# Loads of the keys' first part issued after the position values, and SyncE's loop written out

**Profile.** One profiled execution on the slowest core, in us unless ns is written; L12 is line 12 of the kernel. 1 busy time (PEld: TensorE's weight loads), 2 busy tenths in 40 slices (PEclk: granted clock), 3 DMA queues, 4 the chain that ended last, 5 costly groups with the idle time before them and its releaser, 6 DMA issues. The chain is left out here.

```text
span 1789.1 us, 54459 instructions
## 1 busy us (share of the span) xinstructions
PE 1428.0 (80%) x20654; PEld 1187.0 (66%) x20655; DVE 1215.3 (68%) x3797; ACT 772.2 (43%) x1433; POOL 437.5 (24%) x453
## 2 busy tenths in 40 slices
PE   5998998389999915887878777777778569999998
PEld 3777777388998914676767666656667456666665
DVE  4777777546666634787868786877776666666665
ACT  3555555233333313444445444544444334554443
POOL 1355454730000033333333333332410000000000
PEclk8999999589999957788888887988898769999999
DMA  2222221362222256555555454555552033333333
GB/s 84 72 73 75 78 70 45 106 78 68 68 70 67 59 108 116 102 110 96 101 93 102 95 104 95 99 100 93 99 90 45 2 106 123 113 106 106 107 121 104
DMA packets 145526, 158.78 MB, mean 89 GB/s; under 512 B 16500, under 2 KB 99444, under 8 KB 145224
## 3 DMA queue, kind: packets, MB, share of 16 engines
q1 hardware_dynamic: 127656, 132.89, 32.6%
q0 software_dynamic: 9248, 19.25, 4.8%
q10 hardware_dynamic: 8448, 4.20, 0.8%
HBM read 112.80 MB, written 43.45 MB: 87 GB/s over the span
## 5 line engine op out<-in xcount | busy, mean ns | idle before, releaser
L2048 PE MATMUL d_bank<-d_prod,d_w_f 128*128 128x512 f32 x320 | 164.8, 598 | 0.0
L1426 DVE TENSOR_TENSOR c_att<-c_bank,c_pos 32x64 f32<-32x64 f32 x512 | 127.9, 250 | 45.5 <-PE c_bank L1616 23.1
L1535 PEld LDWEIGHTS c_bank<-c_q_ops,c_k_ops 96*128 96x128 bf16 x4096 | 127.4, 99 | 28.4 <-issue 18.0
L971 PE MATMUL e_bank<-w_w,e_hT 128*128 x1152 | 142.8, 278 | 0.2 <-DVE e_hT L928 0.2
L928 DVE TENSOR_SCALAR e_hT<-e_bank,w_b 128x256 f32<-128x256 f32 x288 | 119.4, 477 | 33.0 <-PE e_bank L48 33.0
L1836 ACT ACTIVATE d_hid<-d_bank 128x512 f32<-128x512 f32 x160 | 93.9, 596 | 108.5 <-PE d_bank L48 106.6
L971 PEld LDWEIGHTS e_bank<-w_w,e_hT 128*128 128x128 f32 x1152 | 137.5, 195 | 0.4 <-issue 0.4
L46 PE MATMUL d_bank<-d_xT_h,d_w_h 128*128 128x512 f32 x192 | 137.6, 717 | 0.0
L1269 ACT ACTIVATE c_sc<-c_bank 128x512 f32<-128x512 f32 x128 | 76.3, 596 | 136.6 <-PE c_bank L1544 136.1
L1204 POOL DMA_INDIRECT c_y<-y_slots,c_slot_i x128 | 124.4, 972 | 43.2 <-issue 41.5
L350 POOL DMA_INDIRECT x_slots<-a_xr,a_slot_i x128 | 125.6, 981 | 36.7 <-issue 34.8
(11 more groups left out here) (343 smaller groups left out, 3655.9 us busy)
## 6 DMA issues: line engine op xcount, KB each, us to landing
d_gate_rows<-d_gate_parts SPq DMA_DIRECT2D x128, 256.0 KB, 5.6
c_k_ops<-c_k_parts SPq DMA_DIRECT2D x96, 256.0 KB
c_q_ops<-c_q_parts SPq DMA_DIRECT2D x96, 128.0 KB, 3.6
e_xs<-x_slots SPq DMA_DIRECT2D x72, 128.0 KB, 2.1
y_slots<-e_y SPq DMA_DIRECT2D x72, 128.0 KB, 1.8
c_k_parts<-c_k_p SPq DMA_DIRECT2D x16, 512.0 KB
a_ctx_f<-in_ctxT SPq DMA_DIRECT2D x16, 256.0 KB, 2.8
x<-in_x SPq DMA_DIRECT2D x16, 256.0 KB, 3.0
```

Source lines behind the costliest of these rows:

```text
L971: ins = pe.matmul(ps_y[1 - par][:, half * D:(half + 1) * D], hT[:, 1 - par, c, half * P:(half + 1) * P], w2[:, bass.ds(e * (FC * D) + c * ...
L1426: ins = dve.tensor_tensor(att[k * SQ:(k + 1) * SQ, bs, t], out[:, k // 2, :, t], pos[u * SQ:(u + 1) * SQ, :, k, bs].rearrange("p t b -> p ...
L1535: pe.matmul(out[:, b // 2, h, :, b % 2], k_ops[:, par, h, bb * 2 * S:(bb + 1) * 2 * S], q_ops[:, par, h, bb // 2, t0:t0 + QT, bb % 2], sta ...
L2048: pe.matmul(ps_out[par][:], w_f[:, at:at + D], prod[:, b, :], start=u == 0, stop=u == UNITS - 1).then_inc(m["prod_free"], 1)
```

**Old kernel.**

- median of 3 runs: 1793.85 us
- profiled execution, its own time: 1791.14 us
- its span: 1789.1 us
- TensorE matmul busy: 1428.0 us (80%)
- VectorE busy: 1215.3 us (68%)
- ScalarE busy: 772.2 us (43%)
- GpSimd busy: 437.5 us (24%)
- L1604 matmuls (position values): 4096, 50.0 us busy, 63.3 us idle before them
- granted TensorE clock, mean: 0.896

**Reference program.**

```python
# x, ctx: (128, 64, 128); 16 heads of 8
def _L1_xattn_ref(query, key, value, pos_k, pos_v, mask, Wq, bq, Wk, bk, Wv, bv, Wo, bo):
    q = proj(query, Wq, bq)
    k = proj(key, Wk, bk)
    v = proj(value, Wv, bv)
    A = jnp.einsum('bhtd,bhsd->bhts', q, k)
    Brel = jnp.einsum('bhtd,tsd->bhts', q, pos_k)
    scores = (A + Brel) / math.sqrt(DK)
    scores = jnp.where(m, neg, scores)
    attn = jax.nn.softmax(scores, axis=-1)
    attn = jnp.where(m, 0.0, attn)
    x = jnp.einsum('bhts,bhsd->bhtd', attn, v)
    x = x + jnp.einsum('bhts,tsd->bhtd', attn, pos_v)
    return x @ Wo.T + bo

x = x + _L1_xattn_ref(_layernorm(x), ctx_1024, ctx_1024, ...)
```

**Patch.** SyncE, before it issues the three loads of the keys' first part (i == 1, j == 0) for slot n, also waits on the semaphore that TensorE raises when the position values are done. It does so from n = 2 on; the value n - 1 is reached when the position values computed in slot n - 1 are done. SyncE's slots are no longer run through `slots` (first slot, a loop of two slots in its body, the last three) but written out as a Python loop over all 16, so the waits are on constants.

```diff
@@ -1170,6 +1170,8 @@
                             some = slice(parts.start, parts.stop)
                             sp.dma_start(store[some].rearrange("i p n -> p i n"), x[:, some, :]).then_inc(stored, 16)
                             sp.wait_ge(stored, 16 * (2 * n + j + 1))
+                            if i == 1 and j == 0 and since(n, 2):
+                                sp.wait_ge(m["pos_done"], n - 1)
                             for t, term in enumerate(TERMS):
                                 if term[i] in parts:
                                     to = (q_ops[t * DP:(t + 1) * DP, par, :, :, :, :].rearrange("k h b t c -> k h (b t c)"),
@@ -1187,7 +1189,8 @@
                     load_inputs(s + 1, 1 - par)
                     spread(s + 1, 1 - par)
 
-                slots(sp, body, lambda: None)
+                for s in range(NS):
+                    body(s, s % 2, s == 0, s == NS - 1)
```

**Estimate beforehand.** The prediction saw no single full engine, only a TensorE stall ahead of the position values to be gained. It summed 1793.9 - 17 (stall) + 8 (later loads) to about 1785 us, range 1770 to 1801 us.

**After the run.** Slower: a run takes 1.1% more time than it did.

The kernel became slower: 1814.69 us as the median of 4 runs (1807.81 to 1816.42), against 1793.55 us for the kernel before in 4 runs. The ratio is 1.0113, with a 95% interval of 1.0085 to 1.0141. The profiled execution has a span of 1812.4 us, 23.3 us more than before, at a mean granted clock of 0.895 (0.896 before).

A forecast was written before the change was run, and what follows sets the result against it.

The forecast's parts named there:

- TensorE's stall inside the position values comes in part from the loads: Ahead of the position values TensorE idles 63.2 us in 22 gaps, read as instructions arriving late behind three 256 KB loads.
- the stall would vanish: With loads issued after the position values, these end at 1008.1 in place of 1011.5 in the slot shown, without the 3.39 us stop.
- most of the stall is off the path, with 1.2 us a slot to be gained: Transposes after the position values need VectorE's c_xn, so a slot gains 0.8 us, 1.2 us as the mean, 17 us over 14.
- the loads would be moved back by 2.4 us: In SyncE's chain the keys' loads go out at 1008.1 instead of 1005.7, and all stores and loads behind them shift.
- a quarter of the shift would be lost (0.6 of 2.4 us): At the next slot's first scores, 0.6 us of the shift is a mean loss, 8 us in all.
- the way to the other side: All 2.4 us reaches the first scores in nearly every slot, gain only 0.8 us: 22 us more, 1816 us; slower 0.23.
- writing SyncE out costs nothing: SyncE's slots written out instead of looped: cost taken as nothing in the sum.

**Why the prediction was wrong.**

The forecast was a gain of 9 us, and the kernel lost 21 us (1793.55 to 1814.69 us). The main cause is that the new wait holds back the whole serial chain of stores and loads on SyncE that brings the next slot's keys and queries, and TensorE waits for its end: its idle time ahead of a slot's first scores rose from 21.8 to 79.9 us. With SyncE written out but without the wait the kernel took 1795.58 us, a ratio of 1.0024 to the kernel before against 1.0113 with the wait, so the wait makes about four fifths of the loss. With the same wait but the keys' second store issued ahead of it, so that it no longer queued behind the late loads, the kernel took 1796.48 us (ratio 1.0022 to the kernel before), and that idle time was 35.7 us. With the loads held back further, until the transposes after the position values, it took 1833.3 us. With them held back only to the middle of the position values it took 1790.2 us.

**That TensorE's stall inside the position values comes in part from the loads: right.** With the loads after them, the idle time ahead of these products fell from 63.2 to 38.7 us. In the slot whose position values run at 1004 to 1012 us before, the gap ahead of the last 56 of the 256 products was 3.39 us; in the same slot after the change it was 2.30 us, at the same place.

**That the stall would vanish: wrong.** The forecast took the end of the position values as if no gap were left. After the change a gap of 1.4 to 2.6 us stays ahead of the last part of the products, with no load of the keys under way. Where a slot has two gaps, 128 products and their 128 weight loads lie between them. The gaps stand after the same product in the kernel before and in the one after, and 8 or 9 products later in each slot than in the one before it (after 149, 158, 166, 175, 183 and 192 products in the first six). So their place goes by the count of instructions and not by the time of the loads. The Trainium skill (Runtime: NRT & Kernel Launch, "Instruction fetch mechanics") says that an engine's instructions are refilled in blocks of 16 KiB, 256 instructions; the spacing of the gaps in the trace agrees with it. It also calls the cost of crossing such a boundary mostly hidden; if these gaps are such crossings, it is not hidden here, where the products take 11 ns each. That late instructions are what these gaps wait for is my reading of the spacing, and no run tested it.

**That most of the stall is off the path, with 1.2 us a slot to be gained: right as far as the traces show.** The transposes need c_xn from VectorE. Before, they started 1.42 us after it was finished as the mean of the 14 slots in question, after the change 0.15 us: they came 1.27 us earlier in relation to it, 17.8 us in all, where the forecast had 17 us out of a stall of 63.2 us. How much of this reached the time no run shows by itself.

**That the loads would be moved back by 2.4 us: this is the step that failed, a term mis-sized.** As the mean of the 12 slots from 761 to 1318 us before, and of the same slots after, the keys' first loads start 2.6 us after the keys' first store before the change and 8.3 us after it with the change: 5.7 us of delay. Two things made the estimate small. The slot it was read from is one where the first store took 3.6 us to land, one of the longest; a typical slot has its loads out when the position values begin. And the gap of about 2 us that stays lies inside the new wait. A delay near the size that the forecast had can be compared: with the wait for half of the position values the loads start 2.0 us later than in the written-out program without a wait, and the kernel took 1790.2 us beside its 1795.58 us, a gain of 5 us where the forecast had 9.

**That a quarter of the shift would be lost (0.6 of 2.4 us): at least a quarter was, of a larger shift.** The mean distance of two slots' first scores rose from (1318.40 - 761.51) / 12 = 46.4 us to (1344.28 - 764.56) / 12 = 48.3 us. That is 1.9 us, a third of the 5.7. The written-out program without the wait is at 46.8 us, which leaves 1.5 us to the wait, a quarter. Whatever the shorter stall gained is already taken off both, so the share of the shift that was lost is this or more. The other 3.8 us were absorbed, nearly all in the chain itself. From the first loads to the last took 27.9 us before and 24.9 us after, because before SyncE waited for the queries' parts, which are ready ahead of it now. Of the rest, 0.6 us lie between the last loads and the first scores, and 0.3 us between the first scores and the next first store. Once that slack is used up most is paid: a further delay of 1.4 us, to behind the transposes, made a slot 1.15 us longer, and the kernel 18.6 us slower than the changed one.

**That the way to the other side is the chain reaching the first scores: right in its mechanism, and near the measured time at 1816 us by luck.** It took 2.4 us of shift and 0.8 us of gain in each of 14 slots; in the traces the shift is 5.7 us, of which 1.9 us a slot was paid net, and the 12 slots measured make up 22.8 of the 23.3 us between the two spans. Too small a shift and too large a share of it that is lost made up for each other.

**That writing SyncE out costs nothing: nearly.** The written-out program without the wait took 1795.58 us beside 1790.43 us, ratio 1.0024 (1.0002 to 1.0045). By the ratios that is a fifth of the slowdown, by its interval between next to nothing and two fifths; why is open.

**What to carry to other kernels.**

A wait placed in a queue that works in order delays everything behind it, so count the delay to the last link of the chain, and price it where the consumer of that last link waits. Read such a delay over many slots, not from one, and leave in it whatever part of the awaited work will still be slow. When a load must be held back, put the independent stores that follow it ahead of the wait: that alone took the kernel from a ratio of 1.0113 to 1.0022. And compare an experiment with the kernel that shares everything but the point in question: the wait for half of the position values looks worth nothing beside the kernel before (1790.2 and 1790.43 us) and is worth 5 us beside the same program without it (1795.58 us).

**What was unexpected of the hardware.**

A gap of 1.4 to 2.6 us stands in TensorE's stream of short products, 256 instructions (128 products and 128 weight loads) behind the one before it where a slot has two, even where no load of the keys is under way. With three loads of 256 KB issued ahead of it the same gap lasts up to 6.7 us. With the same loads issued at the middle of the products it lasted 1.7 to 2.9 us, so by these runs it matters when they go out, and not only that they run beside the gap.

A small store issued right behind large loads is slow. The queries' first store moves 128 KB. In a slot of the kernel before, issued at 1114.81 us with 7 us since the loads ahead of it had gone out, it took 2.2 us to land. In a slot of the changed kernel, issued right behind the keys' last three loads of 256 KB, it took 7.9 us. The time of a store in this chain was set by what stood ahead of it:

```profile
c_q_parts<-c_q_p SPq DMA_DIRECT2D x1, 128.0 KB, 2.2
```

```profile
c_q_parts<-c_q_p SPq DMA_DIRECT2D x1, 128.0 KB, 7.9
```
